# Projecting the counted sequences with features on partitions, and summing their squares on TensorE

**Profile.** One profiled execution on the slowest core, in us unless ns is written; L12 is line 12 of the kernel. 1 busy time (PEld: TensorE's weight loads), 2 busy tenths in 40 slices (PEclk: granted clock), 3 DMA queues, 4 the chain that ended last, 5 costly groups with the idle time before them and its releaser, 6 DMA issues.

```text
span 523.1 us, 9837 instructions; the slowest of 8 cores (520.8 to 523.1 us)
## 1 busy us (share of the span) xinstructions
PE 473.3 (90%) x3160; PEld 153.9 (29%) x3160; DVE 450.1 (86%) x663; ACT 355.3 (68%) x746; POOL 195.6 (37%) x351
## 2 busy tenths in 40 slices
PE   7789889997999999999999999998889966897985
PEld 3122222231332233223323222221234731121443
DVE  5698999998899999999999999999987538884386
ACT  3038788887888878887888888788777120878321
POOL 5827133714643173346307433711145033111024
PEclk9799999999999999999999999999999989799999
DMA  1423311032013103111420311031000005000000
GB/s 40 99 52 112 83 33 32 15 78 66 3 44 76 38 2 89 41 31 27 108 63 2 86 40 36 21 76 41 1 7 9 1 7 115 1 3 4 0 2 20
DMA packets 25842, 21.00 MB, mean 40 GB/s; under 512 B 8312, under 2 KB 23360, under 8 KB 25792
## 3 DMA queue, kind: packets, MB, share of 16 engines
q1 hardware_dynamic: 24832, 19.59, 16.1%
q10 hardware_dynamic: 960, 0.79, 0.7%
HBM read 4.43 MB, written 0.26 MB: 9 GB/s over the span
## 4 chain that ended last, share of the span: by engine, by line
PE 62%; issue 13%; DVE 11%; ACT 5%; POOLq 4%; DMA 2%; POOL 1%; DVEq 0%; SPq 0%; ACTq 0%
PE ps_pv L1204 22%; PE ps_ring L1184 19%; DVE negmax L1413 7%; ACT prob L1002 5%; PE ps_s L1188 4%; PE ps_ring L1279 4%; PE ps_ring L1326 2%; PE ps_ring L1119 2%; PE ps_ring L1288 2%; PE ps_ring L1268 1%; PE ps_s L1336 1%; DVE stats L1432 1%; PE ps_ring L1227 1%; POOLq L686 1%; PE ps_pv L1125 1%
## 5 line engine op out<-in xcount | busy, mean ns | idle before, releaser
L1413 DVE TENSOR_REDUCE negmax<-ps_s 128x2 f32<-128x1024 f32 x288 | 344.6, 1212 | 27.2 <-PE ps_s L1188 22.0
L1002 ACT ACTIVATE prob<-ps_ring 128x512 f32<-128x512 f32 x576 | 309.5, 603 | 65.5 <-PE ps_ring L1184 59.9
L1184 PE MATMUL ps_ring<-qkx 64*128 64x512 bf16 x576 | 189.0, 387 | 18.0 <-DVE negmax L1413 7.0
L1188 PE MATMUL ps_s<-qkx 64*128 64x512 bf16 x576 | 187.5, 390 | 6.0 <-DMA qkx<-parts 3.7
L1204 PE MATMUL ps_pv<-prob,vx 128*32 128x512 f32 (+1 forms) x1248 | 157.0, 579 | 3.4 <-ACT prob L1002 1.2
L1184 PEld LDWEIGHTS ps_ring<-qkx 64*128 64x128 bf16 x576 | 42.2, 93 | 184.6 <-issue 83.6
L661 POOL TENSOR_TENSOR negparts<-negmax,one 128x16 bf16<-128x16 f32 (+1 forms) x40 | 10.1, 251 | 192.5 <-DVE negmax L1413 177.7
L1125 PE MATMUL ps_pv<-zeros,identb 128*128 128x512 bf16 x125 | 37.6, 427 | 9.7 <-POOL identb L866 2.6
L1188 PEld LDWEIGHTS ps_s<-qkx 64*128 64x128 bf16 x576 | 40.4, 93 | 15.0 <-DVE negmax L1413 6.6
L1012 ACT ACTIVATE negT<-ps_ring 64x128 bf16<-64x128 bf16 (+1 forms) x38 | 10.3, 270 | 43.5 <-PE ps_ring L1227 43.5
L1204 PEld LDWEIGHTS ps_pv<-prob,vx 128*32 128x32 f32 x1248 | 25.5, 109 | 44.1 <-issue 27.8
(11 more groups left out here) (254 smaller groups left out, 443.8 us busy)
## 6 DMA issues: line engine op xcount, KB each, us to landing
qkx<-parts SPq DMA_DIRECT2D x204, 64.0 KB, 2.0
x_before<-in_x SPq DMA_DIRECT2D x8, 256.0 KB, 3.2
qkx<-negT SPq DMA_DIRECT2D x72, 8.0 KB
w_sb<-in_w SPq DMA_DIRECT2D x2, 512.0 KB
qkx<-zeros SPq DMA_DIRECT2D x28, 32.0 KB, 1.9
qkx<-parts ACTq DMA_DIRECT2D x12, 64.0 KB, 2.2
raw<-in_wd SPq DMA_DIRECT2D x1, 176.0 KB, 4.1
wv<-in_wv SPq DMA_DIRECT2D x2, 64.0 KB, 3.1
```

The lines of the kernel that those rows point to most:

```text
L1002: sc.activation(prob[:, b % P_RING, hh, :], ps_side[bank], ACT.Exp).then_inc(copied[bank], 1)
L1184: te.matmul(ps_side[bank], kx[slot][rows, h2, P * kt:P * (kt + 1)], qx[slot][rows, h2, :], start=True, stop=True).then_inc(filled[bank], 1)
L1188: last = te.matmul(out, q, k, start=True, stop=True)
L1413: ve.tensor_reduce(negmax[:, unit % 2, u + 1 - PAIR:u + 1], ps_s[pair_place(unit, u)][:], X, ALU.max, negate=True).then_inc(max_done, 1)
```

**Starting point.**

| | value |
|---|---|
| measured, median of 3 | 524.31 us |
| the profiled execution, span of the slowest core | 523.1 us |
| busy PE, DVE, ACT, POOL | 90%, 86%, 68%, 37% |
| chain that ended last: PE, issue, DVE, ACT | 62%, 13%, 11%, 5% |
| `negmax` L1413 DVE, 128x1024 | 1212 ns |
| `prob` L1002 ACT, 128x512 | 603 ns |
| `x_after` L1479 DVE, 128x256, two per unit (135 to 350 us) | 415 ns |
| statistics L1432 DVE on `x_after`, 128x128, four per unit (same stretch) | 277 ns |
| moments L1439 DVE, four per unit (same stretch) | 155 ns |
| `k` L1279 on PE, 256 columns in fp32, in the chain at 268.73 us | 0.63 us |
| `xT_routed` L1034 ACT, 128x512 | 603 ns |

**Computes.**

```python
x = x + attn0(layernorm(x), w_qkv, w_proj, b_proj)      # 16 heads of 8, 8 x 512 tokens, 128 features
h = layernorm(x).reshape(B * T, 128)
logits = h @ Wr + br                                     # 8 experts
idx = argmax(softmax(logits))
mask = one_hot(idx, 8)
pos = cumsum(mask, axis=0) * mask                        # place of each token in its expert's queue
mask = mask * (pos < N // 8)                             # the rest is dropped
x = x + gate * expert_mlp(h, mask)
x = x + attn1(layernorm(x)); x = x + fp4_gated(x)
```

**Modification.** For units 1 to 6 the projection is computed as `projT`, features on partitions and tokens along the columns. Each half transposes its two tiles of `xb` by a product with the identity and adds `wo_c` times `oT` (256 columns) in the same bank. `wo_c`, `bo_c` and the input in `xb` have their mean over the features taken off, so the sum is centred already; ScalarE copies it into `xT_routed`. GpSimd squares it, TensorE sums the squares with a weight of ones into a spare row of each token tile of the logits' bank, and after the turn by VectorE GpSimd computes `rstd` and applies scale and bias to the logits. VectorE's addition, `bn_stats` and `bn_aggr`, GpSimd's two passes of the normalisation, and the four transposes of the normalised input are no longer there in these units. GpSimd writes `xb` from `xc`, and the next `x0` is loaded after the normalisation instead of after `xb`. The own unit's second normalisation uses `xg` instead of `xc`.

```diff
...
 PROJECT_LAST = [(94, ("open",)), (100, ("proj",)), (101, ("projT",)), (101, ("square",)), (102, ("deviation",)),
                 (103, ("copyT",))]
-PROJECT_BESIDE = [(104, ("proj", 0)), (108, ("proj", 1))]
+PROJECT_BESIDE = [(104, ("projT", 0)), (108, ("projT", 1))]
 ATTENTION_LAST = [(at + 8 * q, (kind, q)) for q in range(H // PAIR) for at, kind in ((7, "negsplit"), (11, "neg"))]
...
 ROUTE_OWN = [(112, ("stats", 2)), (114, ("ln", 2)), (128, ("xT", 2)), (132, ("logits",)), (135, ("top",)),
              (137, ("equal",)), (139, ("rank",)), (141, ("argmax",)), (143, ("tally",))]
-ROUTE_BESIDE = [(112, ("stats", 2)), (114, ("ln", 2)), (128, ("xT", 2)), (136, ("logits",)), (141, ("top",)),
-                (144, ("equal",)), (146, ("rank",)), (148, ("argmax",)), (150, ("tally",))]
+ROUTE_BESIDE = [(116, ("squares",)), (128, ("logits",)), (133, ("scale",)), (138, ("top",)),
+                (141, ("equal",)), (144, ("rank",)), (146, ("argmax",)), (148, ("tally",))]
 EXPERTS = [(137, ("expl",)), (142, ("gate",)), (144, ("xg",)), (150, ("maskT",)), (164, ("xgT",))]
...
 }
+def logits_turned(unit):
+    return OWN < unit < LAST - 1
 def halved(kind, unit):
-    return OWN < unit < LAST if kind in ("q", "k", "v") else kind == "proj" and unit < LAST - 1
+    return OWN < unit < LAST if kind in ("q", "k", "v") else kind == "projT" and logits_turned(unit)
 def parts_of(kind, unit):
...
 def pieces_of(unit):
     if unit == OWN + 1:
-        return sorted([(-START[unit] - 32, ("load",))] + ATTENTION + PROJECT_BESIDE + PREPARE_BESIDE[1:]
+        beside = [(-2 if s[1] == ("xb",) else s[0], s[1]) for s in PREPARE_BESIDE[1:]]
+        return sorted([(-START[unit] - 32, ("load",))] + ATTENTION + PROJECT_BESIDE + beside
                       + ROUTE_BESIDE, key=lambda s: s[0])
...
     beside = [(late.get(s[1], s[0]), s[1]) for s in PREPARE_BESIDE]
     return ((ATTENTION_LAST if unit == LAST else ATTENTION)
-            + ([] if unit == LAST else PROJECT_BESIDE if halved("proj", unit) else PROJECT_LAST if unit == LAST - 1 else PROJECT)
+            + ([] if unit == LAST else PROJECT_BESIDE if logits_turned(unit) else PROJECT_LAST if unit == LAST - 1 else PROJECT)
             + (PREPARE_LAST + GATED if unit == LAST else PREPARE if unit == OWN else beside)
...
                 else:
                     engine.drain()
-                    op.tensor_tensor(xc[:], norm_of(n, unit)[:], bcast(moments[:, n, :, 0], D), ALU.subtract)
+                    less = xg if n == 2 else xc
+                    op.tensor_tensor(less[:], norm_of(n, unit)[:], bcast(moments[:, n, :, 0], D), ALU.subtract)
                     engine.drain()
-                    last = op.tensor_tensor(xn[:], xc[:], bcast(rstd[:, n, :], D), ALU.mult)
+                    last = op.tensor_tensor(xn[:], less[:], bcast(rstd[:, n, :], D), ALU.mult)
                 last.then_inc(xn_ready[n], 1)
...
                     engine.wait_ge(weights_in[1], 16 * len(loads[1]))
                 if unit >= 2:
-                    wait_all_copied(engine, "proj", unit - 2)
+                    wait_all_copied(engine, "projT" if logits_turned(unit - 2) else "proj", unit - 2)
                 layer = layer_of(unit)
-                if unit == LAST - 1:
+                if OWN < unit < LAST:
                     engine.wait_ge(centred[0], 3)
-                    op.tensor_tensor(xb[unit % 2][:], x0[:], bcast(moments[:, 0, :, 0], D), ALU.subtract)
-                    engine.drain()
-                    op.tensor_tensor(xb[unit % 2][:], xb[unit % 2][:],
-                                     bo_c[0][:].unsqueeze(1).to_broadcast([P, NT, D]), ALU.add).then_inc(xb_ready, 1)
+                    op.tensor_tensor(xb[unit % 2][:], xc[:], bo_c[0][:].unsqueeze(1).to_broadcast([P, NT, D]),
+                                     ALU.add).then_inc(xb_ready, 1)
                     return
...
                     if kind == "load":
                         if unit > 0:
-                            sp.wait_ge(xb_ready, unit)
+                            sp.wait_ge(xb_ready, 1)
+                            sp.wait_ge(xn_ready[0], unit)
                         sp.dma_start(x0[:, :, :], x[unit].rearrange("(p t) d -> p t d", t=NT)).then_inc(x_loaded, 16)
...
                 gp.memset(kx[1].bitcast(U32), 0x3F803F80).then_inc(ones_rows[1], 1)
                 gp.memset(wr_wide[:], 0.0)
+                gp.memset(ones_wide[:], 0.0)
                 gp.memset(br_column[:], 0.0)
                 gp.memset(raw, 0.0)
                 pool.drain()
+                gp.memset(ones_wide[:, E:E + 1], 1.0)
                 gp.memset(wval[:, 0, 0:1], 0.0).then_inc(raw_zeroed, 1)
...
                                 last = gp.tensor_copy(wqk[1][j][:, 32 * g:32 * (g + 1)], by_group(wqk_in[1][j], g))
                         last.then_inc(placed[1], 1)
+                    if kind == "squares":
+                        wait_all_copied(pool, "projT", unit)
+                        gp.tensor_tensor(squares[:], xT_routed[:], xT_routed[:], ALU.mult).then_inc(squares_ready, 1)
+                    if kind == "scale":
+                        pool.wait_ge(logits_ready, unit)
+                        gp.tensor_scalar(var_eps[:, 2, :], logit_square, 1.0 / D, EPS, ALU.mult, ALU.add)
+                        pool.drain()
+                        gp.tensor_tensor(rstd[:, 2, :], var_eps[:, 2, :], power[:], ALU.pow).then_inc(rstd_ready[2], 1)
+                        pool.drain()
+                        gp.tensor_tensor(logit, logit, bcast(rstd[:, 2, :], E), ALU.mult)
+                        pool.drain()
+                        gp.tensor_tensor(logit, logit, br_sb[:].unsqueeze(1).to_broadcast([P, NT, E]), ALU.add)\
+                          .then_inc(logits_scaled, 1)
                     if kind == "deviation":
...
                                       ps[:].rearrange("p (t h j) -> p t h j", t=NT, j=DH)[:, tiles_of(piece)],
                                       ACT.Copy).then_inc(ps_copied, 1)
+                    if kind == "projT" and logits_turned(unit):
+                        tokens = tokens_of(piece)
+                        wait_filled(act, piece, unit)
+                        sc.activation(xT_routed[:, tokens], ps[:, tokens], ACT.Copy).then_inc(ps_copied, 1)
                     if kind == "logits" and logits_turned(unit):
...
                         if unit > OWN + 1:
                             act.wait_ge(logits_ready, unit - 1)
-                        sc.activation(logitT[:], ps[:, 0:P], ACT.Identity, bias=br_column[:]).then_inc(ps_copied, 1)
+                        sc.activation(logitT[:], ps[:, 0:P], ACT.Copy).then_inc(ps_copied, 1)
                     if kind == "expl":
...
                     done = upto("pair", unit if unit == LAST and step > START[LAST] else LAST - 1, U // PAIR - 1)
                     pe.wait_ge(max_done, done)
-                source = (("xT", layer_of(unit)) if piece[0] in ("q", "k", "v") else
+                source = (None if piece == ("logits",) and logits_turned(unit) else
+                          ("xT", layer_of(unit)) if piece[0] in ("q", "k", "v") else
                           ("projT",) if (piece, unit) == (("logits",), LAST - 1) else SOURCE.get(piece))
...
                                              start=False, stop=(t == NT - 1))
                         last.then_inc(ps_filled, 1)
+                    elif kind == "projT" and logits_turned(unit):
+                        if unit == OWN + 1:
+                            pe.wait_ge(centred[0], 3)
+                        pe.wait_ge(xb_ready, unit + 1)
+                        pe.wait_ge(oT_ready, unit + 1)
+                        tokens = tokens_of(piece)
+                        for t in range(NT)[tiles_of(piece)]:
+                            te.matmul(ps[:, P * t:P * (t + 1)], xb[unit % 2][:, t, :], ident[:],
+                                      start=(t == tiles_of(piece).start), stop=False)
+                        te.matmul(ps[:, tokens], wo_c[0][:], oT[:, tokens], start=False, stop=True)\
+                          .then_inc(ps_filled, 1)
                     elif kind == "projT":
...
                         last.then_inc(ps_filled, 1)
                     if kind == "logits" and logits_turned(unit):
+                        wait_all_copied(pe, "projT", unit)
+                        pe.wait_ge(squares_ready, unit)
                         for t in range(NT):
-                            last = te.matmul(ps[SQUARE * t:SQUARE * (t + 1), 0:P], wr_wide[:],
-                                             xT_routed[:, P * t:P * (t + 1)], start=True, stop=True)
+                            te.matmul(ps[SQUARE * t:SQUARE * (t + 1), 0:P], wr_wide[:],
+                                      xT_routed[:, P * t:P * (t + 1)], start=True, stop=False)
+                        for t in range(NT):
+                            last = te.matmul(ps[SQUARE * t:SQUARE * (t + 1), 0:P], ones_wide[:],
```

(16 more changed lines are left out.)

**Effect.** Slower: a run takes 1.1% more time than it did.

The changed kernel took 530.73 us (median of 4 runs, 529.91 to 532.15) beside 524.71 us of the kernel before on the same chip: a ratio of 1.0112, 95% interval 1.0089 to 1.0135, slower by 6.0 us.

What follows compares the result with a forecast made beforehand. The prediction took TensorE to bound the kernel from the second sequence to the seventh, VectorE being on the chain beside the last counted one. It summed 524.3 + 5.3 - 3.0 = 526.6 us, range 520.5 to 531.

Steps and rivals of the forecast that it cites:

- each half projection gains 0.63 us on the path: TensorE, counted sequences: two fp32 identity products (0.64 us) added per half, the half itself 0.63 us; +1.26 us per sequence.
- the emptied round of the logits gives back 0.32 us: TensorE's rounds in the PE-bound stretch: the round that held the logits falls empty, -0.32 us per sequence.
- 0.13 us more for the doubled logits: TensorE: logits, doubled to about 0.72 us, move into the round of the removed transposes (0.59 us), +0.13 us.
- five sequences lose 5.3 us: Five sequences projecting in the PE-bound stretch, second to seventh sequence: about +1.07 us each, +5.3 us in all.
- VectorE gives back 2.5 us beside the last counted sequence: Sixth projection, beside the last counted sequence, where VectorE is on the chain: 2.5 us given back.
- the tail 0.5 us: Tail: 0.5 us more given back; there TensorE loses 0.59 us of transposes and gains 0.36 us.
- The forecast's rival: All six sequences: VectorE's backlog stretches rounds; half of 15.4 us returns against some 4 us of TensorE: 520.6 us; faster 0.27.
- The two terms of the work: +5.3 us for five sequences in the PE-bound stretch, and -3.0 us beside the last counted sequence and in the tail.

**Why the prediction was right on the side and wrong on the cause.**

Forecast were 526.6 us and a slower kernel; it took 530.73 us, 6.0 us more than the kernel before. The side was right; by these runs more than half of the loss has a cause that the forecast did not have.

The main cause wasn't in the forecast. About 3.5 of the 6.0 us come from nothing that the change computes, but from where the instructions lie: the engines' programs became longer or shorter, and in the second layer, where both kernels compute the same, two points met seams of the instruction streams (so they are read here: a packet of instructions moves at each). With empty instructions added at idle places of the start, 80 on VectorE and 122 on ScalarE, and the load's two waits put back to one, the changed kernel took 527.56 us, a ratio of 1.0045 in place of 1.0112. In the other direction, the kernel before with 48 empty instructions on VectorE and one idle wait per load, and no more, became 0.38% slower. The banks of the tail, which the change also shifts, are not the cause: put back alone, they left the ratio at 1.0105.

How the loss arises there: VectorE's first subtraction in the split of the second layer's q into three parts started 0.37 us late on all eight cores, GpSimd was first at its next step, and VectorE's split ended 1.08 us late (core 4). TensorE, which waits for what VectorE does next, was idle for 2.64 us in place of 1.57 us. On some cores its clock was granted less from there on: on core 1 of the changed kernel the stretch of preparation had 0.88 and the attention behind it 0.88 and 41.4 us, on core 0 of the kernel before 1.00, 1.00 and 40.0 us; both levels of 2.4 and 1.2 GHz occur in such a stretch. The windows of core 0 before and core 1 after (us, busy time by engine, PEclk, DMA share, GB/s):

```profile
422.00:434.30 12.30, 8.26 (x37) 3.88 (x37) 5.28 (x9) 3.02 (x5) 6.45 (x6) 1.00 0.22 46
434.30:474.30 40.00, 31.94 (x208) 7.80 (x212) 37.32 (x34) 25.92 (x54) 5.61 (x28) 1.00 0.13 28
```

```profile
422.80:437.10 14.30, 9.63 (x37) 4.05 (x37) 6.04 (x9) 3.02 (x5) 5.88 (x5) 0.88 0.26 64
437.10:478.50 41.40, 35.54 (x211) 7.96 (x213) 37.44 (x34) 26.12 (x54) 5.62 (x28) 0.88 0.08 19
```

The same 37 matmuls stand in 14.3 us in place of 12.3 us. In the last 4 us ahead of the second layer's first maximum, four of eight cores of the changed kernel show the lower level; so do four of the kernel before with the empty instructions and idle waits, and all eight of the changed kernel with the banks put back, which also start late. Of the five kernels that start on time, two show it on one core and three on none. These are single executions, cores of the kernel before show the lower level elsewhere, and how much of the 3.5 us is clock was not tried by itself. The third part, 0.6 to 1.0 us, is the last transfer of the maxima's rows, for which TensorE waits: a packet of instructions moves among its packets, and with 122 empty instructions in ScalarE's program the packet left and the stretch fell from 16.56 to 15.50 us (15.43 us before).

The other steps, one by one:

- That each half projection gains 0.63 us on the path: the direction held, the size did not. The two products with the identity take 0.64 us, but the product with the weights behind them takes 0.43 us instead of 0.63 us, and what follows up to the next block is 0.16 us shorter (0.22 us in place of 0.38 us); a round grew from 2.88 to 3.14 us. Without the identity products, which leaves the input out of the sum, it was 2.88 us again and the whole kernel 3.8 us faster than with them. The forecast added standalone durations. Its row of 0.63 us holds a weight load ahead of the product, and in the changed kernel the weights are loaded while the identity products still run (core 7: load from 282.33 us, identity products until 282.60 us). And the round was not TensorE's alone: in the kernel before, behind the half, TensorE's load for the second transposed tile waited for ScalarE's exponential, which the longer half no longer does:

```profile
281.37 0.09 PEld L1184 LDWEIGHTS ps_ring<-qkx 64*128 64x128 bf16 x1 [0.29 <-ACT prob L1002]
```

- That the emptied round of the logits gives back 0.32 us, with 0.13 us more for the doubled logits: the first held, as the empty round is 2.56 us. The second did not: the doubled logits took 0.58 us in place of 0.72 us and their round 2.88 us, so nothing was added. With the instructions back in place, units 3 and 4 gained 0.53 us in the halves and ended 0.15 us longer, so nearly 0.4 us came back in each.
- That five sequences lose 5.3 us: units 2 to 6, where they project, are 1.6 us longer with the instructions back in place (0.53, 0.16, 0.14, 0.05 and 0.69 us). Unit 6 varies between cores: ahead of its doubled logits TensorE waits for a transfer (`qkx<-zeros`), 0.86 us on core 3 of the changed kernel and not at all on others, and the round takes 2.88 to 3.81 us. What delays that transfer stays open. Unit 1, with the own sequence's projection, which the diff turns from two halves into one piece, is 0.34 us longer in every changed kernel; the forecast had nothing for it, and it was not taken apart.
- That VectorE gives back 2.5 us beside the last counted sequence, and the tail 0.5 us: this step failed. From the first to the last maximum of that sequence it is 42.72 us in place of 42.63 us, so nothing came back there; the stretch that holds the tail gave 0.1 us back (47.84 us in place of 47.93 us). VectorE's additions and statistics left the chain there and the half projections took their place; without the identity products the stretch was 42.07 us. The forecast's rival, that half of VectorE's 15.4 us comes back and the kernel gets faster, did not show either: even without those products the kernel was 0.28% below the kernel before, about 1.5 us.

The two terms of the work nearly cancelled their errors: forecast were 5.3 - 3.0 = 2.3 us, and the changed kernel with the empty instructions lost 2.4 us. That agreement is luck, and so is it that 530.73 us lies within the forecast range of 520.5 to 531 us, since the 3.5 us that brought it near the upper end were not in the sum.

**What to carry to other kernels.**

Where an unrolled kernel changes its number of instructions, compare the stretches that the change does not touch first: 1 us lost in unchanged code on every core can mean that the place of the instructions moved. Empty instructions at an idle spot of the start, as many as put an engine's program back in place, tell it from a cost of the change. A matmul set behind another in the same filling can cost less than its row alone (here 0.43 us in place of 0.63 us), so price a longer filling by the round, not by adding rows. Relief of an engine counts only where nothing put in its place takes over the chain.

**What the runs showed of the hardware.**

A subtraction of VectorE began 0.37 us later or not by the number of instructions ahead of it in its program alone. 80 empty ones added to the changed program, which make it as long as that of before, turned the delay off; 48 added to the program of before (with an idle wait per load on SyncE), which make it 128 longer than the changed one, turned it on. The page of the kernel before has 24 packets and 0.20 MB of instructions on queue 14, 8 KB each; a cut at every 128 instructions fits both, and no run has another count. That the late start is such a seam is a reading, but the packets bear it out: in the three kernels that start late an 8 KB packet of instructions follows the subtraction by 0.6 to 0.9 us on all cores, and in the five that do not, none does within 3.6 us. The Trainium skill says, in "Runtime: NRT & Kernel Launch", section "Instruction fetch mechanics", that an engine's instructions are refilled in 16 KiB blocks and that crossing one is mostly hidden. The runs differ: the packets have 8 KB, and the places of the cuts were worth about 3.5 us of 530, since two lay on the path; the measurement decides.

A 0.37 us late start came to 1.08 us with the order of two engines reversed: GpSimd's step took 0.62 us when it began ahead of VectorE's first subtraction and 0.98 us behind it, and the subtraction took 0.69 us when it began first and 0.98 us behind. The order does it without the late start too: on one core of the changed kernel with VectorE's program put back, VectorE began behind GpSimd after its copy had come late at the lower clock, and the split's steps took 0.80, 1.22 and 1.35 us. The Trainium skill, "SBUF — State Buffer", section "Who interferes with whom", has it that the order of issue decides which of VectorE and GpSimd blocks; the first rows of the split agree.

A packet of instructions among the 40 small packets of a transfer goes with a delay of what waits for it: on all cores of the kernels that have one there, the scores come 2.45 to 2.78 us after the copy, and on all cores of those that have none, 1.73 to 1.86 us.
